# Attention kernel: the low parts of each job's narrow last pair move from GpSimd to VectorE

**Profile.** One profiled execution on the slowest core, in us unless ns is written; L12 is line 12 of the kernel. 1 busy time (PEld: TensorE's weight loads), 2 busy tenths in 40 slices (PEclk: granted clock), 3 DMA queues, 4 the chain that ended last, 5 costly groups with the idle time before them and its releaser, 6 DMA issues. The chain is left out here.

```text
span 894.8 us, 13881 instructions
## 1 busy us (share of the span) xinstructions
PE 838.1 (94%) x4510; PEld 604.6 (68%) x4510; DVE 649.5 (73%) x1752; ACT 555.8 (62%) x1010; POOL 661.2 (74%) x512
## 2 busy tenths in 40 slices
PE   5857999999999999999999999999978999999994
PEld 4434767667677676676766766767656777877773
DVE  7957677777777777777777777777764777777764
ACT  2531767666666665576666666666645777777783
POOL 3630999899898898998989989889962344444432
PEclk9975999999999999999999999999999999999997
DMA  5578230430403303223043041231001011100011
GB/s 148 177 220 256 100 89 1 106 69 21 92 30 75 90 17 90 48 59 90 1 106 78 13 103 30 65 90 48 1 0 48 24 36 36 36 13 34 26 36 49
DMA packets 25766, 59.23 MB, mean 66 GB/s; under 512 B 4704, under 2 KB 13920, under 8 KB 22368
## 3 DMA queue, kind: packets, MB, share of 16 engines
q1 hardware_dynamic: 25696, 58.35, 24.0%
HBM read 37.32 MB, written 14.20 MB: 58 GB/s over the span
## 5 line engine op out<-in xcount | busy, mean ns | idle before, releaser
L744 POOL TENSOR_TENSOR rest<-prob 128x896 f16<-128x896 f32 (+2 forms) x315 | 505.0, 1634 | 57.4 <-ACT prob L845 57.4
L845 ACT ACTIVATE prob<-s_t 128x512 f32<-128x512 f32 (+1 forms) x576 | 302.6, 573 | 175.6 <-PE s_t L1002 91.6
L892 DVE TENSOR_REDUCE mpart<-s_max 128x1 f32<-128x512 f32 x384 | 261.2, 690 | 105.0 <-PE s_max L988 101.5
L988 PE MATMUL s_max<-ks,qs 96*128 96x512 f32 (+3 forms) x640 | 281.6, 449 | 4.9 <-DVEq L880 4.7
L1043 PE MATMUL acc<-prob,vs 128*99 128x512 bf16 (+3 forms) x640 | 224.4, 356 | 3.5 <-ACT qs L829 1.8
L1045 PE MATMUL acc<-rest,vs 128*99 128x512 f16 (+3 forms) x640 | 214.2, 346 | 0.0
L1002 PE MATMUL s_t<-qs,ks 128*128 128x512 f32 (+3 forms) x640 | 200.8, 386 | 0.0
L888 DVE CUSTOM_DVE_ANT_0 s_max<-s_max,mask_q 128x128 f32<-128x128 f32 (+3 forms) x256 | 125.9, 497 | 33.2 <-PE s_max L988 32.0
L988 PEld LDWEIGHTS s_max<-ks,qs 96*128 96x128 f32 x640 | 124.5, 196 | 29.1 <-issue 4.9
L1002 PEld LDWEIGHTS s_t<-qs,ks 128*128 128x128 f32 x640 | 121.3, 195 | 9.9 <-ACT prob L845 0.4
L1043 PEld LDWEIGHTS acc<-prob,vs 128*99 128x99 bf16 x640 | 80.0, 125 | 44.4 <-issue 8.7
(11 more groups left out here) (136 smaller groups left out, 988.7 us busy)
## 6 DMA issues: line engine op xcount, KB each, us to landing
ks<-k_parts SPq DMA_DIRECT2D x48, 256.0 KB, 6.3
qs<-q_parts SPq DMA_DIRECT2D x46, 256.0 KB, 4.2
vs<-v_parts SPq DMA_DIRECT2D x16, 396.0 KB, 4.8
ql<-y_lat SPq DMA_DIRECT2D x12, 512.0 KB, 2.9
q_parts<-qh SPq DMA_DIRECT2D x16, 256.0 KB, 2.2
q_parts<-ql SPq DMA_DIRECT2D x2, 2048.0 KB, 15.2
ffn_w_raw<-in_ffn_w SPq DMA_DIRECT2D x8, 352.0 KB, 3.0
out<-f_res SPq DMA_DIRECT2D x8, 256.0 KB, 2.3
```

Of the source, the lines that this page charges most:

```text
L744: eng.tensor_tensor(rest[n][:, 0:width], prob[n][:, 0:width], prob[n][:, :].bitcast(BF16)[:, 1::2][:, 0:width], ALU.subtract).then_inc(don ...
L845: act.activation(prob[k % NP_BUF][:, at:at + width], s_t[n % ST_BANKS][:, 0:width], ACT.Exp, scale=ESCALE).then_inc(exp_done, 1)
L892: dve.reduce_max(found, scores, AX.X).then_inc(max_done, 1)
L988: pe.matmul(bank[:, 0:width], qs[e][0:SROWS, q:q + P], ks[e][0:SROWS, c * GT:c * GT + width], start=True, stop=True).then_inc(smax_ready, 1)
```

**Timings so far.**

| | before |
|---|---|
| time, median of 3 runs | 895.27 us (895.24 to 897.98) |
| profiled execution | 896.67 us, span 894.8 us |
| PE busy | 838.1 us (94%) |
| DVE busy | 649.5 us (73%) |
| ACT busy | 555.8 us (62%) |
| POOL busy | 661.2 us (74%) |
| mean granted TensorE clock | 0.971 of full speed |

**Task.**

```python
scores = jnp.einsum('bqhrd,bkhd->bhrqk', q, k) * scale
causal = jnp.tril(jnp.ones((Tq, Tq), dtype=bool))
scores = jnp.where(causal, scores, jnp.finfo(scores.dtype).min)
probs = jax.nn.softmax(scores, axis=-1)
y = jnp.einsum('bhrqk,bkhd->bqhrd', probs, v)
...
x = x + _layernorm(attn(_layernorm(x)), axis=-1)
x = x + _layernorm(ffn(_layernorm(x)), axis=-1)
```

**Change tried.**

`on_vector(number)` says whether the low part of a pair is VectorE's. It now is also for every pair narrower than 512 columns, which is the last pair of each job (384 columns), in all heads up to the branch for the end of the last head. VectorE calls `take_rest` for pair `p + 2` in its step `p`, after the maxima of that step; GpSimd does so for pair `p + 3`. TensorE's wait for the low part goes to the semaphore of the engine that makes it.

```diff
@@ -656,7 +656,7 @@
     h, k = divmod(number, STEPS)
     if h == HEADS - 1 and k > (NCH - LEAD) // 2 + LAG:
         return k % 2 == 0
-    return False
+    return PAIRS[k].width < GT
```

**Outcome.** Run time went up by 2.8%.

| | before | after |
|---|---|---|
| time, median | 896.16 us (895.24 to 897.98, 4 runs) | 921.08 us (920.62 to 921.95, 4 runs) |
| span of the profiled execution | 894.8 us | 918.7 us |
| PE busy | 838.1 us | 850.8 us |
| DVE busy | 649.5 us | 718.8 us |
| ACT busy | 555.8 us | 559.0 us |

The change makes the kernel 2.8% slower: the ratio is 1.0282, with an interval of 1.0265 to 1.0298, or 24.9 us. The clock is the same. All of it is lost in the attention stage: from the first to the last of the 640 score products for the maxima (line L988) before took 644.8 - 72.8 = 572.0 us, after 668.2 - 71.1 = 597.1 us, 25.1 us more.

A forecast was written before the change was run, and what follows sets the result against it. The prediction took TensorE to bound the attention stretch where the change acts. From 895.3 us it took 1 us for GpSimd's relief and added 1 us for a late VectorE, giving 895.3 us, no change, range 890 to 902.

The forecast's parts named there:

- the price of the moved work on VectorE: Low parts of 384 columns: 0.5 us each, estimated from DVE's own low parts, 62 x 0.5 = 31 us more on DVE.
- a VectorE that is half a microsecond late: At job ends it holds back a maximum, at times the next job's scores; three banks cover most; 1 us charged.
- TensorE bounds the stage: Attention stretch: POOL waits 28.3 us for exponentials, DVE 75.7 and 20.2 us for scores, TensorE's weight loads 0.3 us.
- GpSimd's relief can return little: POOL sheds 62 x 0.825 = 51 us, which returns at most 2.8 us of TensorE's waits; 1 us was credited.
- The bound of 2.8 us: TensorE's waits for low parts over the whole kernel, 1.7 and 1.1 us, taken as the most that relief can return.
- The rival of the prediction, stretched instructions: Low parts beside POOL stretched: DVE gains 112 us, TensorE waits 0.15 us for each, near 904 us; slower 0.26.

**Why the prediction was wrong.**

The forecast was no change, 895.3 us in a range of 890 to 902; the kernel took 921.1 us, 24.9 us more than before.

The step that failed is the price of the moved work on VectorE: 0.5 us for each of the 62 instructions of 384 columns, 31 us in all, and from it 1 us for a VectorE that is half a microsecond late. Measured were 1.49 us each, 92 us in all, and a loss of 24.9 us.

The main cause: VectorE's low part is a subtraction with two SBUF inputs, and when it starts while a GpSimd subtraction that reads SBUF runs, it is held until that one is done. The 62 moved instructions take 1.49 us on the mean instead of 0.55 us (92 us instead of 34), 38 of them about 2 us. The following row maximum is late by up to 1.6 us (2.15 - 0.55), and TensorE, which bounds the stage, waits for it: 27.5 us on its weight loads for new scores against 3.4 us before. With GpSimd's own low parts turned into fills that write the same tiles and read nothing, all 62 took 0.55 us, 46 of them beside a running fill, and the kernel took 891.1 us beside 895.4 us of before. A subtraction of the same shape on a tile of VectorE's own, with nobody waiting for it, was held too: added to the kernel before, 62 of these took 1.21 us on the mean, and the kernel 904.2 us beside 895.4 us.

The Trainium skill states this in SBUF — State Buffer, section "Who interferes with whom": "A DVE instruction with two SBUF inputs contends with a GpSimd instruction that reads SBUF". The trace agrees, 2.15 us beside a GpSimd subtraction and 0.55 us beside a fill in the same phase. It adds there that the order of issue decides which of the two is blocked; the trace agrees too, since GpSimd's 1024 columns took 2.18 us for 1.89 where VectorE had started 0.13 us earlier.

Point by point:

- TensorE bounds the stage and GpSimd's relief can return little: right. With the same 62 x 0.825 = 51 us off GpSimd, and its other low parts made cheap fills, the attention stage up to the last score product took 572.1 us, against 572.0 us before; the 4.3 us that this kernel gained arose behind it, in the last head. The bound of 2.8 us was read wrongly: its 1.7 us on weight loads and 1.1 us on products are in the main one wait, at 663.67 us, seen in both rows (1.25 and 1.11 us), and that one is in the last head.
- VectorE's 0.5 us for 384 columns: right for an undisturbed instruction (0.54 to 0.56 us), and wrong as a mean, 1.49 us: this is the step that failed. It was extrapolated from the median of five instructions on VectorE in the last head, where GpSimd has half of the pairs and idles more (24.6 us busy of the 32 us from 640 to 672, against 540.3 us of the 600 us from 72 to 672). One of these five, 2562 ns for 896 columns where another took 1080 ns, started at 648.73 us while GpSimd ran subtractions until 650.34 us, and ended 0.95 us after them; with GpSimd's subtractions replaced by fills, the same instruction, again started at 648.73 us, took 1.09 us. That was the common case to come. The prediction kept it as a rival and left it out of the sum.
- A VectorE that is half a microsecond late is mostly covered by the three banks of scores, at a charge of 1 us: right for half a microsecond. 62 plain instructions of 0.61 us with one SBUF input at the same places left the kernel at 894.7 us beside 895.4. With a hold of 1.4 to 1.6 us on top the weight loads for new scores waited up to 1.0 us.
- The rival of the prediction, stretched instructions, ending near 904 us: the right mechanism, as it turned out, and mis-sized in its last term. 112 us was forecast for their sum and 92 us measured; but each was charged 0.15 us of TensorE's time, and it was 24.9 / 62 = 0.40 us. By the 38 long ones it is 0.66 us each.
- What no step had: the change also sets when GpSimd starts. Freed of the narrow part, it stands waiting for the exponential, and in the 38 long cases it had started 0.1 to 0.4 us ahead of VectorE's instruction. With a useless narrow instruction given back to GpSimd the changed kernel took 907.1 us, 14 us less, and 18 instructions were long instead of 38.

**What to carry to other kernels.**

Before moving an elementwise instruction from GpSimd to VectorE, count its SBUF inputs: with two of them its length on VectorE was here its own 0.54 us plus what was left of GpSimd's current subtraction, less 0.13 us, and with GpSimd's 1.7 to 1.9 us instructions that made about 2 us. One input is not a safe sign by itself (one such instruction of this kernel took 1.84 us instead of 0.35 us, as told below): look in the trace at that very operation beside a busy GpSimd. Where a few instances of the same operation already run on the target engine, look at the longest first and at what ran beside it; the median says nothing of the places to which the change moves it. An engine that spends 23% of its time waiting (95.9 of 420 us here) is still critical to the one that bounds the kernel if a single instruction of it can be late by more than the buffers cover.

**What the runs showed of the hardware.**

- A VectorE subtraction of 384 columns that started while a GpSimd subtraction ran ended 0.41 or 0.42 us after it, in all 41 such cases of the changed kernel (the long ones 2.15, 2.00 and 1.93 us long with GpSimd ending 1.74, 1.59 and 1.52 us after its start). So it was held as a whole, not slowed.
- A GpSimd fill of 1024 float16 columns (0.95 us) and a VectorE subtraction of two SBUF inputs (0.55 us) ran side by side, neither longer than elsewhere.
- A VectorE instruction with one tensor input from SBUF can be held too. In the kernel before, the normalisation of 128 columns of `x_all`, with two numbers per partition beside them, took 1.84 us at 665.99 us, where a GpSimd subtraction had started 0.13 us earlier, against a median of 0.35 us; the same operation with its tensor in PSUM (`s_max`) took 0.40 to 0.41 us, all four times beside a GpSimd subtraction. A row maximum of one SBUF tensor and a multiplication of a PSUM by an SBUF tensor were not held. No run isolates why.

```profile
L259 DVE TENSOR_SCALAR ql<-x_all,fr_mv_b,fr_rstd_b x36: 334/345/1841, 666.0 to 876.2; 128x128 f32<-128x128 f32 x36
...
L259 DVE TENSOR_SCALAR ql<-s_max,fr_mv_a,fr_rstd_a x4: 402/404/410, 657.6 to 658.6; 128x128 f32<-128x128 f32 x4
```

- Adding 57 us of work to GpSimd made the changed kernel 14 us faster, by shifting which of the two engines started first and how much of GpSimd's instruction was left.
